# Projection and routing of the first half moved from behind the causal attention loop into it

## What was changed

The first half's 8 steps of joining and 30 of routing are spread over stacks 8 to 14, in phases 13, 15, ... 23 of each (some left out), where output bank 2 is idle between the first queries' output of one stack and that of the next. VectorE does the first part of a step in its phase and the second two phases later, TensorE its part one phase later, ScalarE two phases later: a step spans about four phases with the next one overlapping. TensorE takes up the bank again only when VectorE has released it. Joining and routing share that one bank, so that the turned tile, the logits and the totals lie side by side, and the logits of each quarter are copied out by VectorE before the next quarter. The third stack buffer no longer shares memory with the router's tiles. The router's order is changed for all four users: a quarter is turned in one step and scored in the next.

```diff
-            of_stack, leave_stack = of_phase()
+            stacks.grow(buf)
             stacks.grow(buf)
...
-            join = JoinProjected(buf, 0, wide[0][:, 0:HALF], wide[1][:, 0:HALF])
-            stacks.grow(of_stack)
-            leave_stack()
-            routed = Router(buf, 0, wide[1][:, HALF:2 * HALF], wide[0][:, HALF:2 * HALF], results)
-            s_rows = sem("rows_out")
-            BEGIN = LAST - LEAD + 4
+            join = JoinProjected(buf, 0, bank[2][:, :], bank[2][:, :], True)
+            routed = Router(buf, 0, bank[2][:, :], bank[2][:, HALF - 2 * CPH * NE:HALF], results)
+            s_rows, s_lent = sem("rows_out"), sem("bank_lent", False)
+            LENT = {8: (13, 15, 17, 19, 21, 23), 9: (13, 15, 17, 19), 10: (13, 15, 17, 19, 21, 23), 11: (13, 15, 17, 21, 23),
+                    12: (13, 15, 17, 19, 21, 23), 13: (13, 15, 17, 19, 21, 23), 14: (13, 15, 17, 19, 21)}
+            step_at = [NP * s + at for s, ats in LENT.items() for at in ats]
+            last_of = {NP * s + ats[-1] for s, ats in LENT.items()}
...
+                                if half_of(t - 3) % 2 == 0 and half_of(t - 3) // 2 - 1 in LENT:
+                                    e.wait_ge(s_lent, half_of(t - 3) // 2 - 8)
...
-                        if t == BEGIN:
-                            e.wait_ge(s_sf, LAST)
-                            e.wait_ge(s_m, PRIME + 2 * STEPS)
-                        if t >= BEGIN:
-                            next(steps, None)
-                    drain(steps)
+                        if t - 1 in step_at:
+                            e.wait_ge(s_y, PRIME + 2 * ((t - 1) // NP) + 1)
+                            next(steps)
...
-                        if t >= BEGIN:
-                            next(steps, None)
-                    drain(steps)
+                        if t - 2 in step_at:
+                            next(steps)
+                            if t - 2 in last_of:
+                                e.sem_inc(s_lent, 1)
+                        if t in step_at:
+                            next(steps)
...
-                        if t == LAST - 2 * NP:
+                        if t == 8 * NP + 5:
                             e.wait_ge(s_y, PRIME + 4 * NG)
-                        if t >= LAST - 2 * NP:
+                        if t >= 8 * NP + 5:
                             next(staging, None)
...
+        def by_step(parts):
+
+
+            for n, _ in enumerate(parts):
+                if n % 2 == 0:
+                    yield
...
+                    yield
+                    yield
+                    e.wait_ge(self.lg, PRIME + q + 1)
+                    then(e.tensor_copy(self.prob[:, q % 2 * CPH:(q % 2 + 1) * CPH, q // 2, :], self.logits))
+                    yield
...
-                def score(q):
+                    yield
                     e.wait_ge(self.ev, PRIME + q + 1)
                     for c in range(CPH):
-                        ins = e.matmul(self.logits[:, (q % 2) * CPH + c, q // 2, :], self.xnT[q % 2][:, c * P:(c + 1) * P],
-                                       rwt[:, :], start=True, stop=True)
+                        ins = e.matmul(self.logits[:, c, :], self.xnT[q % 2][:, c * P:(c + 1) * P], rwt[:, :], start=True, stop=True)
                     ins.then_inc(self.lg, 1)
-
-                yield
-                yield
-                turn(0)
-                yield
-                for q in range(1, 4):
-                    score(q - 1)
-                    turn(q)
-                    yield
-                score(3)
-                yield
+                    yield
```

More of the change, by code:

```diff
@@ L580, in attend_causal @@
             rsum = buf("rsum", [P, CPH, GH, 1])
-            join = JoinProjected(buf, 0, wide[0][:, 0:HALF], wide[1][:, 0:HALF])
-            stacks.grow(of_stack)
-            leave_stack()
-            routed = Router(buf, 0, wide[1][:, HALF:2 * HALF], wide[0][:, HALF:2 * HALF], results)
-            s_rows = sem("rows_out")
-            BEGIN = LAST - LEAD + 4
+            join = JoinProjected(buf, 0, bank[2][:, :], bank[2][:, :], True)
[5 more added lines that the diff above has]
+            last_of = {NP * s + ats[-1] for s, ats in LENT.items()}
+            assert len(step_at) == join.STEPS + routed.STEPS
             def begins(H):
@@ L1054, in _ @@
                 def _(e):
-                    steps = in_turn(join.vector(e), routed.vector(e))
+                    steps = by_step(in_turn(join.vector(e), routed.vector(e)))
                     for t in range(-LEAD, LAST + 8):
@@ L1174, in mk_program, with __init__ @@
         class JoinProjected:
-            STEPS = 5
-            def __init__(self, buf, h, turned, out):
-                self.h, self.turned, self.out = h, turned, out
+            STEPS = 8
+            def __init__(self, buf, h, turned, out, shared):
+                self.h, self.turned, self.out, self.shared = h, turned, out, shared
                 self.stage = buf(f"stage{h}", [P, 2, NC, D])
@@ L1192, in tensor @@
             def tensor(self, e):
-                for q in range(self.STEPS):
-                    if q >= 1:
[L1195 to L1207, removed]
+                for q in range(4):
+                    b, hh = divmod(q, 2)
+                    e.wait_ge(self.g, NG * (b + 1))
+                    if q >= 1 and self.shared:
+                        e.wait_ge(self.add, PRIME + q)
+                    for c in range(CPH):
+                        ins = e.transpose(self.turned[:, c * P:(c + 1) * P], self.stage[:, b, hh * CPH + c, :], ident[:, :])
+                    ins.then_inc(self.t, 1)
+                    yield
+                    e.wait_ge(self.ev, PRIME + q + 1)
+                    if q >= 1:
+                        e.wait_ge(self.add, PRIME + q)
+                    for c in range(CPH):
+                        ins = e.matmul(self.out[:, c * P:(c + 1) * P], self.stT[q % 2][:, c * P:(c + 1) * P], wa[:, 4, :],
+                                       start=True, stop=True)
+                    ins.then_inc(self.mm, 1)
@@ L1208, in tensor @@
                     yield
             def scalar(self, e):
[L1211 to L1216, removed]
+                for q in range(4):
+                    e.wait_ge(self.t, PRIME + q + 1)
+                    e.activation(self.stT[q % 2][:, :], self.turned[:, :], ACT.Copy).then_inc(self.ev, 1)
+                    yield
@@ L1217, in scalar @@
                     yield
             def vector(self, e):
[L1220 to L1227, removed]
+                for q in range(4):
+                    yield
+                    yield
+                    yield
+                    e.wait_ge(self.mm, PRIME + q + 1)
+                    at = self.h * 2 * NC + q * CPH
+                    rows = x_sb[:, at:at + CPH, :]
+                    e.tensor_tensor(rows, self.out[:, :].rearrange("p (c d) -> p c d", c=CPH), rows, ALU.add).then_inc(self.add, 1)
+                    e.wait_ge(self.add, PRIME + q + 1)
@@ L1233, in mk_program @@
         class JoinPlain:
+            STEPS = 2
             def __init__(self, h):
@@ L1271, in mk_program @@
         class Router:
-            STEPS = 29
+            STEPS = 30
             def __init__(self, buf, h, side, counts, kept):
@@ L1283, in __init__ @@
                 self.byrow = buf(f"byrow{h}", [P, P])
-                self.reached = buf(f"reached{h}", [P, 3, P])
                 self.count, self.count2 = buf(f"count{h}", [P, 3], BF16), buf(f"count2{h}", [P, 2], BF16)
@@ L1299, in __init__ @@
                 self.known = sem("gates_known")
-                self.logits = counts[:, 0:P].rearrange("p (c b e) -> p c b e", c=NC, b=2)
-                self.totals = counts[:, P:P + 16]
+                self.logits = counts[:, 0:CPH * NE].rearrange("p (c e) -> p c e", c=CPH)
+                self.totals = counts[:, CPH * NE:CPH * NE + 16]
             def xn_of(self, q, c):
@@ L1352, in vector @@
                 mb = self.m.rearrange("p (n o) -> p n o", o=1).broadcast_to([P, 2 * NC, NE])
[L1353 to L1356, removed]
+                then(e.tensor_reduce(m, by_expert, AX.X, ALU.max))
+                e.tensor_tensor(by_expert, by_expert, mb, ALU.subtract).then_inc(self.sub, 1)
+                yield
                 yield
@@ L1365, in vector @@
                 then(e.tensor_copy(self.byrow[:, :], self.side[:, 0:P]))
+                yield
                 def reach(at):
                     for j in range(3):
-                        ins = e.tensor_scalar(self.reached[:, j, :], self.byrow[:, :], at[:, j:j + 1].bitcast(F32), None,
+                        ins = e.tensor_scalar((self.mask, self.tie, self.scan)[j][:, :], self.byrow[:, :], at[:, j:j + 1].bitcast(F32), None,
                                               ALU.is_ge, ALU.add, accum_out=self.count[:, j:j + 1])
                     ins.then_inc(self.cnt, 1)
-                def take(i):
+                for i in range(NDIGIT):
+                    if i == 0:
```

(41 more changed lines are left out.)

2 lines of the change are left out of this document (removed).

## What the kernel has to compute

```python
x = x + attn_a(layernorm(x))           # causal, B=4, T=1024, D=128, ends in  attn @ W_o
x = x + ffn(layernorm(x))
x = x + attn_b(layernorm(x))           # plain attention, no output projection
x = x + ffn(layernorm(x))

def ffn(x):                             # 8 experts, hidden 512
    scores = softmax(einsum('bsd,ed->bse', x, router_w))
    gate_vals, sel_idx = top_k(swapaxes(scores, 1, 2), capacity)      # 257 tokens per expert and sequence
    h = gelu(einsum('becd,edh->bech', x[b_idx, sel_idx], w1) + b1)
    y = einsum('bech,ehd->becd', h, w2) + b2
    return zeros_like(x).at[b_idx, sel_idx].add(y * gate_vals[..., None])
```

## Where the time went without the edit

| | before |
|---|---|
| median of 3 executions | 2109.9 us (2109.49 to 2114.27) |
| the profiled execution | 2109.37 us, span 2107.6 us |
| TensorE busy in the span | 1827.1 us, 87% |
| VectorE busy | 1414.8 us, 67% |
| ScalarE busy | 1170.0 us, 56% |
| GpSimd busy | 540.6 us, 26% |
| TensorE in 300 to 400 us (causal loop) | 99.49 us busy, granted clock 1.00 |
| TensorE in 740 to 760 us (behind the loop) | 4.14 us busy, granted clock 0.50 |

### Its profile

One profiled execution on the slowest core, in us unless ns is written; L12 is line 12 of the kernel. 1 busy time (PEld: TensorE's weight loads), 2 busy tenths in 40 slices (PEclk: granted clock), 3 DMA queues, 4 the chain that ended last, 5 costly groups with the idle time before them and its releaser, 6 DMA issues. The chain is left out here.

```text
span 2107.6 us, 41210 instructions
## 1 busy us (share of the span) xinstructions
PE 1827.1 (87%) x15317; PEld 955.6 (45%) x15317; DVE 1414.8 (67%) x3155; ACT 1170.0 (56%) x2376; POOL 540.6 (26%) x766
## 2 busy tenths in 40 slices
PE   3789999999999748989568999999999999488896
PEld 1355656666665536666331222222222223166664
DVE  4566666666666565642359999999999996746431
ACT  1326666666666513322155888888888887242231
POOL 1031212121222025677440000000000000146773
PEclk9769999999999858988777999999999998578897
DMA  3863662644440024232230000000000000242323
GB/s 103 218 124 60 116 113 48 121 86 79 92 82 2 22 82 98 34 60 38 33 140 26 17 32 17 17 23 27 17 17 28 21 2 21 71 102 37 58 38 79
DMA packets 107959, 126.49 MB, mean 60 GB/s; under 512 B 14600, under 2 KB 69104, under 8 KB 107760
## 3 DMA queue, kind: packets, MB, share of 16 engines
q1 hardware_dynamic: 83568, 106.48, 21.4%
q0 software_dynamic: 24192, 17.38, 6.2%
HBM read 87.22 MB, written 35.65 MB: 58 GB/s over the span
## 5 line engine op out<-in xcount | busy, mean ns | idle before, releaser
L1061 DVE TENSOR_REDUCE mx<-wide 128x2 f32<-128x1024 f32 x512 | 603.5, 1220 | 51.3 <-PE wide L986 38.9
L1095 ACT ACTIVATE pT<-bank 128x512 f32<-128x512 f32 x1024 | 555.2, 595 | 94.3 <-PE bank L979 86.6
L783 ACT ACTIVATE pT<-bank 128x512 f32<-128x512 f32 (+3 forms) x768 | 350.1, 490 | 237.7 <-PE bank L639 217.1
L986 PE MATMUL wide<-k_st,q_st 48*128 48x512 bf16 x1024 | 352.1, 399 | 23.4 <-DVE mx L1061 12.9
L979 PE MATMUL bank<-q_st,k_st 51*128 51x512 bf16 x1024 | 354.1, 393 | 20.8 <-ACT pT L1095 5.4
L746 DVE TENSOR_REDUCE mx<-wide 128x1 f32<-128x640 f32 (+3 forms) x256 | 257.9, 1022 | 119.8 <-PE wide L649 115.3
L995 PE MATMUL bank<-pT,vst 128*32 128x256 f32 x4096 | 336.0, 400 | 0.0
L649 PE MATMUL wide<-k_st,q_st 120*128 120x512 f32 (+3 forms) x768 | 308.5, 413 | 3.1 <-DVE mx L746 1.8
L639 PE MATMUL bank<-q_st,k_st 122*128 122x512 f32 (+3 forms) x768 | 297.4, 393 | 3.1 <-ACT pT L783 1.0
L1600 POOL DMA_INDIRECT acc_rows<-yg,idx x128 | 202.4, 1581 | 129.8 <-DVE yg L1839 91.4
L979 PEld LDWEIGHTS bank<-q_st,k_st 51*128 51x128 bf16 x1024 | 90.2, 93 | 308.5 <-ACT pT L1095 264.4
(11 more groups left out here) (293 smaller groups left out, 1874.5 us busy)
## 6 DMA issues: line engine op xcount, KB each, us to landing
q_st<-rope_split SPq DMA_DIRECT2D x72, 256.0 KB
k_st<-rope_split SPq DMA_DIRECT2D x72, 256.0 KB
qk_split<-parts SPq DMA_DIRECT2D x8, 1024.0 KB, 7.6
q_st<-qk_split SPq DMA_DIRECT2D x96, 64.0 KB
k_st<-qk_split SPq DMA_DIRECT2D x96, 64.0 KB
qk_parts<-parts SPq DMA_DIRECT2D x8, 768.0 KB, 4.5
xn_rows<-xn SPq DMA_DIRECT2D x8, 512.0 KB, 2.9
w1b<-in_L_ffn_w SPq DMA_DIRECT2D x16, 256.0 KB
```

Of the source, the lines that this page charges most:

```text
L783: e.activation(pT[:, u % NPB, q0:HALF], bank[u % 2][:, q0:HALF], ACT.Exp, scale=scale).then_inc(s_p, 1)
L986: e.matmul(wide[w % 2][:, r * HALF:(r + 1) * HALF], q_st[at][64 * r:64 * r + MROW, pair, q0:q0 + P], k_st[at][64 * r:64 * r + MROW, pair, ...
L1061: e.tensor_reduce(mx[G % 2][:, kh, pair:GH:2, c], wide[w % 2][:, :].rearrange("p (r k) -> p r k", r=2), AX.X, ALU.max).then_inc(s_sf, 1)
L1095: e.activation(pT[:, u % NPB, :], bank[u % 2][:, :], ACT.Exp, scale=scale).then_inc(s_p, 1)
```

## Forecast, written ahead of the run

TensorE was taken to bound the causal loop, a chain of TensorE waiting for VectorE the routing behind it. 2109.9 - 41 + 12.5 + 11 + 4 gave about 2096 us, range 2083 to 2111.

## Timing with the edit

New time over old: 1.0037, so close to no change.

The changed kernel takes 2123.17 us against 2114.45 us (medians): ratio 1.0037, 95% interval 1.0026 to 1.0048. It is slower by 8.7 us by the medians; 2096 was forecast. The kernel before is at 2114.45 in the 20 executions of this comparison, and was at 2109.9 in the three from which the forecast was summed: counted from its own base, the forecast was 13.5 us down, and 8.7 us up were measured.

The account below looks back on a forecast made before the run.

Parts of the forecast that it names:

- 4 us more for the changed orders outside the loop: Plain attention's tail and both expert stages: turning and scoring a quarter no longer overlap the next one, 4 us more.
- 41 us off the tail: Tail between last stack's first tiles and last routing product: 73.6 us becomes 33, with 23.5 us of exponentials stretched to 33.
- 12.5 us of work on top in the loop: Causal loop, TensorE: 8.5 us for output projections and score products plus 4 us for transposes and small sums.
- 0.3 us of stall for each of 38 steps, 11 us: Causal loop: an allowance of 0.3 us stall per step, 11 us in all, including ScalarE's detours.
- near the whole: Steps two phases apart: VectorE's 2.0 us of reducing plus up to 1.8 us of digit chain nearly fill two phases.
- The way to the other side: Each of 38 steps stalls TensorE 1.0 us instead of 0.3, adding 27 us, giving 2123 us; slower was given 0.10.

Follow-up runs that it names:

- the move alone: Changed kernel with the plain attention and both expert stages given back the old joining and router, new ones only in the causal loop; 0.9977 of the kernel before.

## Looking back

### Why the prediction was wrong

The forecast was 2096 us, 13.5 us below the 2109.9 us from which it was summed; the measured change is 8.7 us upward (2114.45 to 2123.17), ratio 1.0037. Of these 22 us, the saving in the tail was put too high by 9.5, the cost outside the causal loop too low by about 8.5, and the stalls in the loop too low by 4.3. The main cause of the measured slowdown is one wait in the first expert stage: VectorE was set to go through six of the new, finer steps of joining, which put the addition of the third output projection ahead of its picks of tokens for the third expert. VectorE stood 13.3 us, TensorE 4.3 us for the picks, and the stretch from the turning of the first expert's rows to that of the second's took 23.5 us instead of 16.6. With two of these steps fewer there, and nothing else changed, the kernel ran at 1.0000 (0.9986 to 1.0014) of the kernel before, against 1.0037 with the wait.

The loop, below, is the stretch from the 17th to the 32nd and last turned row maxima; the tail is what follows, up to the second half's first turned tile in the expert stage. Point by point:

- **"4 us more for the changed orders outside the loop".** This term was off by the largest factor, and it turned the sign: without it the change is a small gain. By the traces the first expert cost 7 us and the plain attention's end 3 to 4 us. With the old joining and router everywhere but in the causal loop the ratio was 0.9977 (0.9962 to 0.9991), so this part of the change costs about 0.6% (1.0037 less 0.9977), 12 to 13 us, uncertain by some 4. The step that failed: it was priced as lost overlap of turning and scoring, without following what each engine's stream has ahead of what; six of the finer steps of joining changed the count of additions ahead of the picks from two to three.
- **"41 us off the tail".** It was 31.5 us: 80.9 us became 49.3. The last stack was taken to be limited by ScalarE, 48 exponentials or 23.5 us, stretched to 33; from its first tiles to its last turned output it took 40.7. In fact TensorE ran it at half clock for some 25 us (granted clock 0.54 from 717 to 742, TensorE busy 23.27 us of 25). The clock fell behind two waits for VectorE of 2.05 and 1.77 us at the router's end, with TensorE busy 3.39 of 6 us. With the routing's last steps three places earlier, the granted clock over the whole tail was 0.91 instead of 0.67, TensorE's busy time for the same work 29.67 us instead of 38.15, and the tail 42.1 us instead of 49.3; the last stack took 33.9 us, close to the 33 forecast. So about 7.2 of the 9.5 us by which this term was too large are the clock's, and the path through ScalarE was right at full clock.
- **"12.5 us of work on top in the loop".** Right as a total: TensorE's busy time in the loop rose by 12.8 us.
- **"0.3 us of stall for each of 38 steps, 11 us".** Measured 15.3 us, 0.4 us a step: 7.5 us for the 15 digits, the rest mostly in a few long pieces of VectorE's work, 1.7 to 2.0 us each. The kind of wait was right, TensorE for VectorE, and the size 4 us short; it was not spread over the steps, since the eight joining steps bring no wait that the trace lists. The 2.0 and 1.8 us of a step that the forecast names beside each other are also more than two phases, not "near the whole" of them: a stack of 24 phases takes 36.1 us in the kernel before (17th to 19th turned row maxima), so two take 3.0. In a kernel whose digits compare only 16 of the 128 columns, so that its choice of tokens is wrong, the waits for them fell from 7.5 to 1.8 us.
- **The way to the other side**, a stall of 1.0 us in each step and 2123 us, named the measured 2123 us by another road, which is a coincidence: the longest wait for a digit is 0.7 us, and half a microsecond is the mean.

Together, by the traces: loop +28.1, tail -31.5, first expert +6.9, plain attention's end +3.5, which is +7, and 8.7 were measured between the medians. The move by itself gains 0.23% (0.09 to 0.38), because the work that it hid in the loop costs nearly as much there as it had cost behind it. Packing the steps earlier did not help (1.0049, the loop 312.5 instead of 304.9 us), because such a fall of the clock then came in the loop, behind the layer norm's statistics. With the two free places behind the statistics kept and the router's end two phases earlier, and the old joining and router elsewhere, the kernel ran at 0.9949 (0.9931 to 0.9967); whether that is better than the 0.9977 of the move alone, the intervals leave open.

Open: how the 5 us between the kernel with the one wait undone (1.0000) and the kernel with the old orders (0.9977) divide; their intervals overlap, and only the 3 to 4 us of the plain attention's end are seen in the traces. Why every kernel with the move reaches the loop's 17th half some 3 to 4 us later than the one trace of the kernel before is not known. A tail wholly at full clock with a loop that keeps its clock was not reached.

### What to carry to other kernels

Work moved under an engine that is busy 99% of the time is not hidden: it costs its full duration and every wait that it brings, here 28 us for 31 us saved. Where a shared piece of code is cut into other steps, go through every caller and ask for each engine what now stands ahead of what; a loop count set to six where four keep the old order was worth the whole slowdown here. And place the waits that cannot be avoided where much of TensorE's own work lies around them: two waits of 1 to 2 us close together cost 7 to 8 us more through the clock here. That is no guarantee, as one of the traces below shows.

### What the runs showed of the hardware

- Two waits of 1.67 and 1.21 us, close together in a loop where TensorE is otherwise busy nearly all the time, brought the granted clock to 0.50 and cost 8.4 us in the stretch around them (9.8 us in a second kernel with the same places). A wait of 1.68 us with more work behind it (busy 3.32 of 5 us) left it at 1.00, in four of the five kernels that have the work there.
- The fifth of them has the same code at the same place and lost the clock: 0.79 from 509 to 525 us in the kernel with the shorter digits, which come later, against 1.00 with the move alone, TensorE busy 14.36 and 14.29 us of 16. The Trainium skill ("TensorE: Matmul & The Clock Gate", Part 1) says that the gate's window is free-running and that the moment of the change differs from run to run; the two traces fit that but cannot show it, and a single profile is thin evidence for a place at the edge.
- Once down, the clock did not return with the work. Behind those two waits it stood at 0.50 from 515 to 525 us although TensorE was busy all 10 of them, and in the changed kernel's tail at 0.54 over 25 us with TensorE busy 23.27. What brings it back, these traces do not show.
- What the clock costs in the tail: the same 286 or 287 matmul records took TensorE 38.15, 33.91 and 29.67 us at a mean granted clock of 0.67, 0.80 and 0.91, and the tail 49.3, 45.8 and 42.1 us.
- TensorE alternating with ScalarE, idle 0.26 to 0.46 us at every second pair of tiles, kept the full clock from 742 to 757 us in the changed kernel (busy 12.07 of 15 us), but does not always: with the router's end two phases earlier it fell from 1.00 to 0.62 (733.5 to 738 us) behind waits of 0.46 and 0.47 us for ScalarE alone.
